# Attention: the query's row sums of squares by transposes and ScalarE, in place of products with a column of ones

## The chip, the cores and the metric

One Trainium2 chip, one of its cores. The core has TensorE (PE, with its weight loads on a row of their own, PEld), VectorE (DVE), ScalarE (ACT), GpSimd (POOL) and SyncE (SP, which issues transfers). The engines run side by side, each through its own list of instructions in order, and meet at semaphores. The metric is the device time of one execution in microseconds (us), lower is better. SBUF is the on-chip memory that all engines read, PSUM the eight banks into which TensorE writes its products.

## The reference, cut to what matters

Four layers follow one another: an attention, a feed-forward layer, a second attention with many heads, and a layer of experts. The change lies in the second attention, which is this (4 sequences of 512 rows, 16 query heads of 128, 4 key and value heads):

```
q = (hidden_states @ Wq).reshape(B, S, N_HEADS, HEAD_DIM)
k = (encoder_hidden_states @ Wk).reshape(B, S_enc, N_KV_HEADS, HEAD_DIM)
v = (encoder_hidden_states @ Wv).reshape(B, S_enc, N_KV_HEADS, HEAD_DIM)
q = rms_norm(q, q_norm_w)        # w * x * rsqrt(mean(x*x) + eps), over the 128 of a head
k = rms_norm(k, k_norm_w)
...
scores = jnp.einsum('bqhd,bkhd->bhqk', q, k) * scale
probs = jax.nn.softmax(scores, axis=-1)
out = jnp.einsum('bhqk,bkhd->bqhd', probs, v)
out = out.reshape(B, S, N_HEADS * HEAD_DIM)
return out @ Wo
```

What the change touches is the mean of x*x over a head's 128 values, for each of the 512 rows of a query head.

## The kernel before

The kernel runs the layers as stages: `stage_context`, `stage_ffn`, `stage_attention`, `stage_experts`. Products are made in three passes of split numbers (`three_pass`, L109 to L111): each operand is a high part and a low remainder.

`stage_attention` (L1031) runs 16 iterations, one for each pair of a sequence and a key head; an iteration serves four query heads, each in four tiles of 128 query rows. So there are 64 query heads, and 16 steps `u` to an iteration, four to a head. Each engine has its own function `step(it, u)`, which lists by hand what that engine issues in that step; the order on an engine is the order of these lines. Steps are counted so that on the same step number the engines work on different tiles: in step `u` TensorE transposes the probabilities of tile `u` (`turn`, L1577), weighs the values with earlier ones (`weigh_values`, L1591) and makes the scores of tile `u + 3` (`scores`, L1550); VectorE takes the maximum of the scores of tile `u + 2` (`maximum`) and normalises the probabilities of tile `u + 1` (`normalise`); ScalarE copies the transposed probabilities of tile `u` out of PSUM (`transposed_hi`, writing `pt_hi`) and makes the exponentials of tile `u + 2` (`exp`).

The next head's query is made a head ahead. In the last of a head's four steps (`u % 4 == 3`) TensorE projects it into the bank `p_q` (`query`, L1527), with the 128 values of the head on the partitions and the 512 query rows along the bank. In the following step (`u % 4 == 0`, called the first step here) ScalarE makes the high part `q_hi` from that bank (L1356) and then its squares `q_sq` (L1359), and VectorE makes the remainder `q_lo` (L1421), which waits for both. In the second step (`u % 4 == 1`) TensorE makes the sums (`square_sums`, L1542): four products of a 128x128 tile of squares with a column of ones, written over the first four columns of `p_q`, so that they wait until `q_lo` has read the bank. VectorE reads the four columns (`read_sums`, L1424, tile `q_ms`), and GpSimd raises them to a power (`query_scale`, L1267, tile `q_rs`), which the maximum of the next head's first tile needs on VectorE (`shift`, L1434).

The same bank `p_q` also takes the output projection of an earlier pair of heads (`project`, L1605), in the second and the third step of each head. So in the second step `project` waits on TensorE for the semaphore `ms_read`, that is, until `read_sums` has run (L1646). VectorE adds that projection to `x` (`add`, L1465).

In the first twelve iterations the stage also merges expert weights (a product `delta` and a few VectorE and GpSimd operations to a head); in the last three the routing of the first sequences to the experts is put between.

The lines that set the order around the change on TensorE:

```
if u % 2 == 0 and (at := home(it, u - 3, U)):
    weigh_values(*at)
if at := home(it, u, U):
    turn(...)
if u % 2 == 1 and (at := home(it, u - 3, U)):
    weigh_values(*at)
if u % TT == 1 and (at := query_head(it, u - 2)):
    square_sums(*at)
if at := home(it, u + 3, U):
    scores(*at)
```

Of the kernel before, what the change touches and what calls it, by code (L numbers as in the profile page):

```python
# [18 lines left out]
ACT = mybir.ActivationFunctionType  # L19
AX = mybir.AxisListType  # L20

P = 128
B, S, D = 4, 512, 512
KT = D // P
TT = S // P
# [3 lines left out]
NH, G, DH = 16, 4, 128  # L29
HG = NH // G  # L30
# [1000 lines left out]
def stage_attention(K, wq, wo, q_norm_w, keys, values, gup, down, lora_a, lora_b, split, gate, row_space):  # L1031
# [5 lines left out]
    with ExitStack() as ctx:  # L1037
# [11 lines left out]
        k_in = sb("k_in", [P, 2, 2, S], F32R)  # L1049
        v_in = sb("v_in", [P, TT, 2, DH], F32R)  # L1050
        q_hi, q_lo = sb("q_hi", [P, 2, S], F32R), sb("q_lo", [P, 2, S], F32R)
        q_sq = sb("q_sq", [P, S])
        q_ms = sb("q_ms", [P, 2, TT])
        q_rs = sb("q_rs", [P, 2, TT])
        neg_max = sb("neg_max", [P, U])
# [23 lines left out]
        values_in = [Signal(K, f"a_values_in{n}", unit=16) for n in range(2)]  # L1079
        ones_made = Signal(K, "a_ones_made")  # L1080
        q_made = Signal(K, "a_q_product", per=HG)
        q_squared = Signal(K, "a_q_squared", per=HG)
        q_hi_made = Signal(K, "a_q_hi", per=HG)
        q_lo_made = Signal(K, "a_q_lo", per=HG)
        ms_made = Signal(K, "a_q_square_sums", per=HG)
# [37 lines left out]
        def home(it, n, per):  # L1123

            if isinstance(it, int) and not 0 <= it * per + n < ITS * per:
                return None
            return it + n // per if n // per else it, n % per

        def query_head(it, u):

            return home(it, (u + 5) // TT, HG)
# [214 lines left out]
        def _(act):  # L1346
# [5 lines left out]
            def split_query(it, h):  # L1352
                act.wait_ge(q_made.sem, q_made.at(h, it))
                if s_made.given((h - 1) * TT - 1, it):
                    act.wait_ge(s_made.sem, s_made.at((h - 1) * TT - 1, it))
                act.activation(q_hi[:, h % 2, :], p_q[:, :], ACT.Copy, scale=qw[:, 0:1]).then_inc(q_hi_made.sem, 1)  # L1356
                if ms_made.given(h - 1, it):
                    act.wait_ge(ms_made.sem, ms_made.at(h - 1, it))
                act.activation(q_sq[:, :], p_q[:, :], ACT.Square).then_inc(q_squared.sem, 1)  # L1359

            def exp(it, u):
                act.wait_ge(bias_made.sem, bias_made.at(u, it))
# [19 lines left out]
            def step(it, u):  # L1382
                if u % TT == 2 and (at := home(it, (u - 6) // TT, HG)):
                    head_out(*at)
                if u % TT == 0 and (at := query_head(it, u - 1)):
                    split_query(*at)
                if at := home(it, u, U):
                    transposed_hi(*at)
                if at := home(it, u + 2, U):
                    exp(*at)  # L1390
                for b, v in routed(it, u):
                    if v in NORM:
                        route.scalar_norm(act, b, NORM[v])
                    if v in TURN:
                        route.scalar_copy(act, b, TURN[v], p_t[0])
                    if v == EXP_AT:
                        route.scalar_exp(act, b)
# [13 lines left out]
        def _(dve):  # L1411
# [5 lines left out]

            def split_query(it, h):
                dve.wait_ge(q_hi_made.sem, q_hi_made.at(h, it))
                dve.wait_ge(q_squared.sem, q_squared.at(h, it))  # L1420
                dve.scalar_tensor_tensor(q_lo[:, h % 2, :], p_q[:, :], qw[:, 0:1], f32(q_hi[:, h % 2, :]),  # L1421
                                         ALU.mult, ALU.subtract).then_inc(q_lo_made.sem, 1)

            def read_sums(it, h):  # L1424
                dve.wait_ge(ms_made.sem, ms_made.at(h, it))
                dve.tensor_scalar(q_ms[:, h % 2, :], p_q[:, 0:TT], DH * RMS_EPS, None,  # L1426
                                  ALU.add).then_inc(ms_read.sem, 1)

            def maximum(it, u):
# [93 lines left out]
        def _(pe):  # L1523
# [15 lines left out]
                                     K.xt_hi[:, k, cols], K.xt_lo[:, k, cols], k == 0, k == KT - 1)  # L1539
                ins.then_inc(q_made.sem, 1)  # L1540

            def square_sums(it, h):  # L1542
                pe.wait_ge(q_squared.sem, q_squared.at(h, it))
                pe.wait_ge(q_lo_made.sem, q_lo_made.at(h, it))
                for t in range(TT):
                    ins = pe.matmul(p_q[:, t:t + 1], q_sq[:, t * P:(t + 1) * P], ones[:, :],
                                    start=True, stop=True)
                ins.then_inc(ms_made.sem, 1)

            def scores(it, u):  # L1550
                h, qt = divmod(u, TT)
# [67 lines left out]
            def step(it, u, late=None, opened=False):  # L1619
# [3 lines left out]
                    turn(*at, merged=late is not None and u > 0 or opened and u == 0)  # L1623
                if u % 2 == 1 and (at := home(it, u - 3, U)):
                    weigh_values(*at)
                if u % TT == 1 and (at := query_head(it, u - 2)):
                    square_sums(*at)
                if at := home(it, u + 3, U):
                    scores(*at)
                for b, v in routed(it, u):  # L1630
                    if b == 0 and v == GATE_AT - 1:
                        pe.wait_ge(exp_made.sem, exp_made.at(U - 1, MITS))
                        route.tensor_gate(pe, r_bank)
                    if v in TURN:
                        if pt_lo_made.given(u - 1, it) and u - 1 < U:
                            pe.wait_ge(pt_lo_made.sem, pt_lo_made.at(u - 1, it))
                        route.tensor_turn(pe, b, TURN[v], p_t[0])
                    if v in LOGITS:
                        if b == 0 and LOGITS[v] == 0:
                            pe.wait_ge(route.gate_steps.sem, route.gate_steps.at(0))  # L1640
                        route.tensor_logits(pe, b, LOGITS[v], r_bank)
                    if v == RANK_AT:
                        route.tensor_rank(pe, b, r_bank)
# [769 lines left out]
```

## Time and profile before

| | |
|---|---|
| time, median of 3 runs | 1784.97 us (1782.06 to 1785.19) |
| the profiled execution's own time | 1788.91 us |
| its span in the trace | 1787.1 us |
| TensorE busy | 1556.5 us, 87% of the span |
| VectorE busy | 1158.3 us, 65% |
| ScalarE busy | 767.4 us, 43% |
| GpSimd busy | 519.0 us, 29% |
| attention stage in the trace | from about 560 to about 1490 us |

The share of the whole span is a mean over stages. In the attention stage TensorE is busy without a gap in most stretches, and a head takes 14.0 us. A busy TensorE row can hide waits, since the ends of matmuls are modelled: the distance from one start to the next tells what an instruction really takes there.

### The profile page before, as it was taken

The page shows a single profiled execution, that of the slowest core. Times are in us where ns is not written, and L with a number is a line of the kernel's source. Part 1 is how long each engine was busy: PE and PEld are TensorE (multiplying, and loading weights), DVE is VectorE, ACT ScalarE, POOL GpSimd, SP SyncE. Part 2 cuts the span into 40 slices and gives each one's busy share as a digit, 9 for nine tenths or more (in the row PEclk, how much of TensorE's full clock was granted, in tenths as well). Part 3 has the DMA queues.
Part 4 walks back from the last instruction along what each step waited for, and adds up shares of the span by engine and source line. Part 5 has one row for each costly group of instructions (what it writes and reads, how often), then busy time and mean ns, then how long its engine had stood idle before and what let it go on. Part 6 is the DMA issues. An engine that isn't in the chain of part 4 may idle for free. (4 is left out here: it accounts for less than half of the span.)

```text
span 1787.1 us, 27570 instructions
## 1 busy us (share of the span) xinstructions
PE 1556.5 (87%) x8434; PEld 1318.9 (74%) x8434; DVE 1158.3 (65%) x2414; ACT 767.4 (43%) x1629; POOL 519.0 (29%) x485
## 2 busy tenths in 40 slices
PE   4577666999996999999999999999999996599970
PEld 3465554787785888888888888888888885488860
DVE  7678846744434877778777787777776785233324
ACT  3444425344432645455455455454555551133320
POOL 2687641201100422233222332223211323100006
PEclk8788887999997999999999999999999997699995
DMA  4331233799702132222322223222000104655718
GB/s 141 118 141 59 106 107 135 228 287 287 151 1 68 56 112 92 80 88 70 110 86 86 86 76 106 89 92 71 28 26 25 54 26 189 240 221 188 257 71 264
DMA packets 157117, 210.65 MB, mean 118 GB/s; under 512 B 9696, under 2 KB 102240, under 8 KB 154736
## 3 DMA queue, kind: packets, MB, share of 16 engines
q1 hardware_dynamic: 150768, 167.73, 29.1%
q0 software_dynamic: 6272, 41.95, 6.6%
q8 instruction: 42, 0.69, 0.2%
q14 instruction: 35, 0.29, 0.0%
HBM read 104.39 MB, written 105.25 MB: 117 GB/s over the span
## 5 line engine op out<-in xcount | busy, mean ns | idle before, releaser
L1365 ACT ACTIVATE prob<-p_s,a_bias,q_rs 128x512 f32<-128x512 f32 x256 | 199.0, 777 | 39.4 <-DVE a_bias L1438 38.9
L1373 ACT ACTIVATE pt_hi<-p_t 128x512 fp32r<-128x512 f32 x256 | 152.8, 597 | 72.4 <-PE p_t L1587 72.4
L1431 DVE TENSOR_REDUCE neg_max<-p_s 128x1 f32<-128x512 f32 x256 | 174.0, 680 | 3.1 <-PE p_s L111 2.7
L1452 DVE TENSOR_TENSOR pt_lo<-p_t,pt_hi 128x512 fp32r<-128x512 f32 x256 | 174.5, 682 | 0.3 <-ACT pt_hi L1373 0.3
L1269 POOL TENSOR_TENSOR q_rs<-q_ms,power 128x4 f32<-128x4 f32 x64 | 75.3, 1176 | 307.3 <-DVE q_ms L1426 307.3
L109 PE MATMUL p_o<-pt_hi,v_in 128*128 128x256 f32 x512 | 154.0, 301 | 1.1 <-issue 0.9
L1587 PE MATMUL p_t<-ident,prob 128*128 128x128 f32 x1024 | 153.8, 273 | 0.6 <-DVE prob L1447 0.5
L111 PE MATMUL p_o<-pt_hi,v_in 128*128 128x256 f32 x512 | 143.1, 279 | 0.0
L110 PE MATMUL p_o<-pt_lo,v_in 128*128 128x256 f32 x512 | 142.4, 278 | 0.0
L1587 PEld LDWEIGHTS p_t<-ident,prob 128*128 128x128 f32 x1024 | 122.7, 141 | 18.8 <-DVE prob L1447 1.8
L1421 DVE SCALAR_TENSOR_TENSOR q_lo<-p_q,qw,q_hi 128x512 fp32r<-128x512 f32 x64 | 48.0, 751 | 135.6 <-ACT q_sq L1359 135.6
L1447 DVE TENSOR_SCALAR prob<-prob,a_inv 128x512 f32<-128x512 f32 x256 | 127.4, 498 | 0.0
L1356 ACT ACTIVATE q_hi<-p_q,qw 128x512 fp32r<-128x512 f32 x64 | 44.1, 688 | 190.1 <-PE p_q L111 190.1
L1465 DVE SCALAR_TENSOR_TENSOR x<-p_q,gates,x 128x512 f32 (+1 forms) x128 | 96.0, 750 | 35.1 <-PE p_q L111 32.9
L109 PE MATMUL p_s<-k_in,q_hi 128*128 (+1 forms) x256 | 117.3, 458 | 0.0
L992 PE MATMUL p_h<-xt_hi,w1q 128*128 128x512 f32 (+1 forms) x256 | 103.9, 406 | 10.8 <-DVE w1q L867 10.8
L1004 PE MATMUL f_y<-w2q,h_hi 128*128 128x512 f32 x256 | 102.3, 400 | 8.4 <-DVE h_lo L892 8.4
L1301 POOL CAST m_hi<-m_raw 128x512 fp32r<-128x512 f32 x48 | 29.3, 611 | 270.3 <-DVE m_raw L1471 270.3
L109 PE MATMUL p_q<-wo_hi,o_hi 128*128 128x512 f32 x256 | 103.1, 403 | 5.1 <-DVE x L1465 3.7
L109 PE MATMUL p_q<-xt_hi,wq_hi 128*128 (+1 forms) x256 | 101.8, 398 | 3.3 <-DVE wq_lo L1414 3.1
L892 DVE TENSOR_TENSOR h_lo<-f_act,h_hi 128x512 fp32r<-128x512 f32 x64 | 48.0, 751 | 86.7 <-ACT h_hi L964 86.5
L111 PE MATMUL p_s<-k_in,q_lo 128*128 (+1 forms) x256 | 102.1, 399 | 0.0
(284 smaller groups left out, 4271.1 us busy)
## 6 DMA issues: line engine op xcount, KB each, us to landing
expert_rows<-f_zeros SPq DMA_DIRECT2D x16, 2304.0 KB, 19.4
e_w<-expert_weights POOLq DMA_DIRECT2D x8, 3072.0 KB, 12.1
expert_weights<-m_hi SPq DMA_DIRECT2D x48, 256.0 KB, 2.1
expert_weights<-m_raw SPq DMA_DIRECT2D x48, 256.0 KB, 2.3
normed_rows<-expert_rows SPq DMA_DIRECT2D x39, 256.0 KB, 5.4
expert_results<-e_y SPq DMA_DIRECT2D x39, 256.0 KB, 2.3
keys_split<-k_out SPq DMA_DIRECT2D x4, 2048.0 KB, 6.4
values_split<-v_out SPq DMA_DIRECT2D x4, 2048.0 KB, 11.3
```

Of the source, the lines that this page charges most:

```text
L109: pe.matmul(out, lhs_hi, rhs_hi, start=start, stop=False)
L110: pe.matmul(out, lhs_hi, rhs_lo, start=False, stop=False)
L111: return pe.matmul(out, lhs_lo, rhs_hi, start=False, stop=stop)
L992: pe.matmul(p_h[f % 2][:, :], w, K.xt_hi[:, k, cols], start=k == 0, stop=False)
L1004: pe.matmul(p_y[t][:, :], h_hi[:, f % 2, rows], w2q[:, f, :], start=f == 0, stop=False)
L1365: act.activation(prob[:, u % 4, :], score_bank(it, u)[:, :], ACT.Exp, bias=bias[:, u:u + 1], scale=q_rs[:, u // TT % 2, u % TT:u % TT + 1] ...
L1373: act.activation(pt_hi[:, u // 2 % 2, :, (u % 2) * P:(u % 2 + 1) * P], p_t[u % 2][:, :].rearrange("p (t n) -> p t n", t=TT), ACT.Copy).the ...
L1431: dve.tensor_reduce(neg_max[:, u:u + 1], score_bank(it, u)[:, :], AX.X, ALU.max, negate=True).then_inc(max_made.sem, 1)
L1447: dve.tensor_scalar(prob[:, u % 4, :], prob[:, u % 4, :], inv[:, u:u + 1], None, ALU.mult).then_inc(p_made.sem, 1)
L1452: dve.tensor_tensor(pt_lo[:, u // 2 % 2, :, (u % 2) * P:(u % 2 + 1) * P], p_t[u % 2][:, :].rearrange("p (t n) -> p t n", t=TT), f32(pt_hi[ ...
L1465: dve.scalar_tensor_tensor(xt, p_q[:, :], K.gates[:, 1:2], xt, ALU.mult, ALU.add).then_inc(y_added.sem, 1)
L1587: ins = pe.transpose(p_t[u % 2][:, t * P:(t + 1) * P], prob[:, u % 4, t * P:(t + 1) * P], K.ident[:, :])
```

## The change

The squares are no longer summed by TensorE. ScalarE now copies the query as it is out of the bank (tile `q_raw`, in place of the squares `q_sq`). TensorE transposes the four 128x128 tiles of `q_raw` back into the bank `p_q` (`turn_query`), so that the query rows lie on the partitions. ScalarE then squares each transposed tile and sums along the row in the same instruction (a new `square_sums`, with `accum_out` into `q_sum`); the squares themselves are written over `q_raw`. `read_sums` on VectorE takes the sums from `q_sum` in SBUF, no longer from the bank.

On TensorE the four transposes stand in the first step of a head, after the scores; the four products with ones stood in the second step, before the scores. They wait for the same two things, the copy (or the squares) and `q_lo`. On ScalarE the four squares stand in the second step, between `transposed_hi` and `exp`. The wait of `project` for `ms_read` stays where it was.

```diff
+            def square_sums(it, h):
+                act.wait_ge(q_turned.sem, q_turned.at(h, it))
+                if ms_read.given(h - 2, it):
+                    act.wait_ge(ms_read.sem, ms_read.at(h - 2, it))
+                for t in range(TT):
+                    cols = slice(t * P, (t + 1) * P)
+                    ins = act.activation(q_raw[:, cols], p_q[:, cols], ACT.Square, accum_out=q_sum[:, h % 2, t:t + 1])
+                ins.then_inc(ms_made.sem, 1)
...
-                act.activation(q_sq[:, :], p_q[:, :], ACT.Square).then_inc(q_squared.sem, 1)
+                act.activation(q_raw[:, :], p_q[:, :], ACT.Copy).then_inc(q_copied.sem, 1)
...
                 if at := home(it, u, U):
                     transposed_hi(*at)
+                if u % TT == 1 and (at := query_head(it, u - 2)):
+                    square_sums(*at)
                 if at := home(it, u + 2, U):
                     exp(*at)
...
             def read_sums(it, h):
                 dve.wait_ge(ms_made.sem, ms_made.at(h, it))
-                dve.tensor_scalar(q_ms[:, h % 2, :], p_q[:, 0:TT], DH * RMS_EPS, None,
+                dve.tensor_scalar(q_ms[:, h % 2, :], q_sum[:, h % 2, :], DH * RMS_EPS, None,
...
-            def square_sums(it, h):
-                pe.wait_ge(q_squared.sem, q_squared.at(h, it))
+            def turn_query(it, h):
+                pe.wait_ge(q_copied.sem, q_copied.at(h, it))
                 pe.wait_ge(q_lo_made.sem, q_lo_made.at(h, it))
                 for t in range(TT):
-                    ins = pe.matmul(p_q[:, t:t + 1], q_sq[:, t * P:(t + 1) * P], ones[:, :],
-                                    start=True, stop=True)
-                ins.then_inc(ms_made.sem, 1)
+                    cols = slice(t * P, (t + 1) * P)
+                    ins = pe.transpose(p_q[:, cols], q_raw[:, cols], K.ident[:, :])
+                ins.then_inc(q_turned.sem, 1)
...
-                if u % TT == 1 and (at := query_head(it, u - 2)):
-                    square_sums(*at)
                 if at := home(it, u + 3, U):
                     scores(*at)
+                if u % TT == 0 and (at := query_head(it, u - 1)):
+                    turn_query(*at)
```

What TensorE issues in the second step of a head in the loop before the change, from the last products with the values (`p_o`) over the four sums (L1546, into `p_q`) and the scores (`p_s`) to the wait of the output projection:

```order
L109 MATMUL p_o<-pt_hi,v_in 128x256
L110 MATMUL p_o<-pt_lo,v_in 128x256
L111 MATMUL p_o<-pt_hi,v_in 128x256
L1543 REGISTER_ALU
L1546 MATMUL p_q<-a_ones,q_sq 128x1 [waits a_q_lo,a_q_squared]
L1546 MATMUL p_q<-a_ones,q_sq 128x1 x3
L109 MATMUL p_s<-k_in,q_hi 128x512 [waits a_q_lo,a_exp]
L110 MATMUL p_s<-k_in,q_hi 128x512
L111 MATMUL p_s<-k_in,q_lo 128x512
L1608 ISA [waits a_q_square_sums_read]
```

And TensorE after the change, from the scores of the first step over the transposes of the query (L1560) to the transposes of the probabilities (`p_t`, L1600) with which the second step begins:

```order
L109 MATMUL p_s<-k_in,q_hi 128x512 [waits a_exp]
L110 MATMUL p_s<-k_in,q_hi 128x512
L111 MATMUL p_s<-k_in,q_lo 128x512
L1556 REGISTER_ALU
L1560 MATMUL p_q<-ident,q_raw 128x128 [waits a_q_lo,a_q_copied]
L1560 MATMUL p_q<-ident,q_raw 128x128 x3
L1591 REGISTER_ALU
L1600 MATMUL p_t<-ident,prob 128x128 [waits a_pt_lo,a_probabilities]
L1600 MATMUL p_t<-ident,prob 128x128 x3
```

The instruction that waits for `q_lo` has moved ahead of the second step's transposes and products with the values; the second step now runs from those products straight into the scores and then to the wait for the sums.

ScalarE in the first and second step of a head after the change:

```order
L1358 ACTIVATE q_hi<-p_q,qw 128x512 [waits a_scores,a_q_product]
L1361 ACTIVATE q_raw<-p_q 128x512 [waits a_q_square_sums]
L1384 ACTIVATE pt_hi<-p_t 128x4x128 [waits a_heads_out,a_transposed]
L1373 REGISTER_ALU
L1376 ACTIVATE prob,a_total<-p_s,a_bias,q_rs 128x512 [waits a_transposed,a_bias_made]
L1384 ACTIVATE pt_hi<-p_t 128x4x128 [waits a_transposed]
L1369 ACTIVATE q_raw,q_sum<-p_q 128x128 [waits a_q_square_sums_read,a_q_transposed]
L1369 ACTIVATE q_raw,q_sum<-p_q 128x128 x3
L1373 REGISTER_ALU
L1376 ACTIVATE prob,a_total<-p_s,a_bias,q_rs 128x512 [waits a_transposed,a_bias_made]
```

The four squares with row sums are new there and stand behind the second step's copy of the transposed probabilities; the instruction ahead of them (L1361) was the squares of the whole bank.

## Rows read from the trace of the kernel before

**Rows 1.** The page: busy time of each engine, share, instructions.
```profile
PE 1556.5 (87%) x8434; PEld 1318.9 (74%) x8434; DVE 1158.3 (65%) x2414; ACT 767.4 (43%) x1629; POOL 519.0 (29%) x485
```
**Rows 2.** Windows, four heads: engines' busy us (instructions), PEclk, DMA share, GB/s.
```profile
896.00:952.00 56.00, 56.00 (x342) 49.02 (x341) 43.92 (x105) 28.08 (x61) 13.08 (x12) 1.00 0.23 78
```
**Rows 3.** Timeline of PE, one head: start, us, engine, line, operation, tiles.
```profile
907.70 0.39 PE L111 MATMUL p_q<-xt_hi,wq_lo 128*128 x1
...
909.54 0.40 PE L111 MATMUL p_s<-k_in,q_lo 128*128 x1
909.78 0.60 PE L1587 MATMUL p_t<-ident,prob 128*128 128x128 f32 x4
910.13 0.36 PE L109 MATMUL p_o<-pt_hi,v_in 128*128 128x256 f32 x1
...
910.90 0.95 PE L1546 MATMUL p_q<-a_ones,q_sq 128*128 128x1 f32 x8
911.71 0.48 PE L109 MATMUL p_s<-k_in,q_hi 128*128 x1
...
912.49 0.39 PE L109 MATMUL p_q<-wo_hi,o_hi 128*128 128x512 f32 x1
...
914.59 0.60 PE L1587 MATMUL p_t<-ident,prob 128*128 128x128 f32 x4
...
921.70 0.39 PE L111 MATMUL p_q<-xt_hi,wq_lo 128*128 x1
```
**Rows 4.** Timeline of DVE, the same head and the next's first operation.
```profile
909.49 0.75 DVE L1421 SCALAR_TENSOR_TENSOR q_lo<-p_q,qw,q_hi 128x512 fp32r<-128x512 f32 x1 [2.08 <-ACT q_sq L1359]
...
911.88 0.16 DVE L1426 TENSOR_SCALAR q_ms<-p_q 128x4 f32<-128x4 f32 x1 [0.26 <-PE p_q L1546]
911.96 0.48 DVE L1447 TENSOR_SCALAR prob<-prob,a_inv 128x512 f32<-128x512 f32 x1
...
923.40 0.75 DVE L1421 SCALAR_TENSOR_TENSOR q_lo<-p_q,qw,q_hi 128x512 fp32r<-128x512 f32 x1 [2.06 <-ACT q_sq L1359]
```
**Rows 5.** Timeline of ACT, the same head.
```profile
908.21 0.69 ACT L1356 ACTIVATE q_hi<-p_q,qw 128x512 fp32r<-128x512 f32 x1 [3.10 <-PE p_q L111]
908.80 0.59 ACT L1359 ACTIVATE q_sq<-p_q 128x512 f32<-128x512 f32 x1
909.35 0.60 ACT L1373 ACTIVATE pt_hi<-p_t 128x512 fp32r<-128x512 f32 x1
909.84 0.77 ACT L1365 ACTIVATE prob<-p_s,a_bias,q_rs 128x512 f32<-128x512 f32 x1
```
**Rows 6.** Timeline: transposes on PE and the copy that ACT waits for.
```profile
903.12 0.60 PE L1587 MATMUL p_t<-ident,prob 128*128 128x128 f32 x4
...
903.76 0.60 ACT L1373 ACTIVATE pt_hi<-p_t 128x512 fp32r<-128x512 f32 x1 [1.04 <-PE p_t L1587]
```
**Rows 7.** Timeline of ACT in the context stage: four squares with row sums.
```profile
133.41 0.28 ACT L308 ACTIVATE k_sq<-p_key 128x128 f32<-128x128 f32 x1 [2.27 <-PE p_key L111]
133.58 0.19 ACT L308 ACTIVATION_READ_ACCUMULATOR k_sq<-p_key 128x1 f32 x1
133.67 0.27 ACT L308 ACTIVATE k_sq<-p_key 128x128 f32<-128x128 f32 x1
...
134.33 0.22 ACT L308 ACTIVATION_READ_ACCUMULATOR k_sq<-p_key 128x1 f32 x1
```
**Rows 8.** Timeline in a routing stretch: the output projection waits for the sums.
```profile
1395.39 0.15 DVE L1426 TENSOR_SCALAR q_ms<-p_q 128x4 f32<-128x4 f32 x1
...
1395.60 0.50 PE L109 MATMUL p_q<-wo_hi,o_hi 128*128 128x512 f32 x1 [0.62 <-DVE q_ms L1426]
...
1395.93 0.39 PE L110 MATMUL p_q<-wo_lo,o_hi 128*128 128x512 f32 x1
```
**Rows 9.** Windows of 10 us, columns as in rows 2.
```profile
320.00:330.00 10.00, 8.73 (x37) 6.56 (x36) 8.72 (x11) 3.32 (x6) 0.00 (x0) 1.00 0.51 166
...
570.00:580.00 10.00, 9.42 (x34) 7.86 (x35) 4.01 (x12) 2.82 (x6) 1.01 (x1) 0.66 0.52 162
```

More of the change, by code:

```diff
@@ L1051, in stage_attention @@
         q_hi, q_lo = sb("q_hi", [P, 2, S], F32R), sb("q_lo", [P, 2, S], F32R)
-        q_sq = sb("q_sq", [P, S])
+        q_raw = sb("q_raw", [P, S])
+        q_sum = sb("q_sum", [P, 2, TT])
         q_ms = sb("q_ms", [P, 2, TT])
@@ L1081, in stage_attention @@
         q_made = Signal(K, "a_q_product", per=HG)
-        q_squared = Signal(K, "a_q_squared", per=HG)
+        q_copied = Signal(K, "a_q_copied", per=HG)
+        q_turned = Signal(K, "a_q_transposed", per=HG)
         q_hi_made = Signal(K, "a_q_hi", per=HG)
@@ L1419, in split_query @@
                 dve.wait_ge(q_hi_made.sem, q_hi_made.at(h, it))
-                dve.wait_ge(q_squared.sem, q_squared.at(h, it))
+                dve.wait_ge(q_copied.sem, q_copied.at(h, it))
                 dve.scalar_tensor_tensor(q_lo[:, h % 2, :], p_q[:, :], qw[:, 0:1], f32(q_hi[:, h % 2, :]),
```

## The prediction

> **What bounds the kernel now.** I read the page's busy times, then the windows by stage, then the timeline of single heads on TensorE, VectorE and ScalarE. They name TensorE as the busiest engine, 87% of the span [rows 1]. The window of four heads says more: TensorE has no idle time in it, at the full clock (1.00, the 2.4 GHz level), while VectorE works 43.92 and ScalarE 28.08 of 56 us [rows 2]. So in the attention stage every microsecond on TensorE's path is a microsecond of the kernel, and the other engines cost something only where TensorE waits for them. The path of one head is the distance from one query's last product to the next one's: 907.70 to 921.70, 14.00 us [rows 3]. There are 64 heads.
>
> I count one head from that start, 907.70, as zero. TensorE's starts before the change are then: transposes of the second step 2.08, products with the values 2.43, the four sums 3.20, scores 4.01, output projection 4.79 [rows 3]. On the others, `q_hi` runs from 0.51, the squares `q_sq` from 1.10 to 1.69, `q_lo` from 1.79 to 2.54 [rows 4, 5]; in the next head `q_lo` ends 2.45 after that query's last product [rows 3, 4], so I take 2.50. The sums wait for `q_lo` too, but they are issued at 3.20, when it is long done. This is what the reader is to see: the products ahead of the sums cover a chain of 2.5 us over ScalarE and VectorE.
>
> **The change part by part.** What goes: the sums took from 910.90 to the next start at 911.71, 0.81 us of TensorE [rows 3]. What comes there: four transposes of 128x128, the shape of those that the kernel has; these take 0.35 us from their start to the next one (909.78 to 910.13) [rows 3]. By work alone TensorE gains 0.46 us a head.
>
> The copy `q_raw` instead of the squares costs ScalarE the same, one pass over 128x512 of the bank: the plain copy `pt_hi` takes 0.60 us where the squares take 0.59 [rows 5]. `q_lo` therefore still ends at 2.50.
>
> The first new wait: the transposes of the query are ready to be issued after the scores of the first step, at 2.08, and need `q_lo`, at 2.50. What a wait costs on top is shown where the projection waits for the sums: `q_ms` ends at 1395.54, the product starts at 1395.60, and the next follows 0.33 us later [rows 8], where a product of that size otherwise takes 0.24 us (909.54 to 909.78) [rows 3]; I take 0.06 us to start and 0.10 us to get going again. So the transposes start at 2.56, a stall of 0.48 us, and the second step's own transposes at 2.56 + 0.35 + 0.10 = 3.01, not at 2.08. The wait is in order: behind it stand the second step's transposes, the products with the values and the scores, and the next `pt_hi` on ScalarE waits for those transposes. The chain starts and ends on TensorE (from the query's last product to its transposes), so no slack elsewhere can make it shorter.
>
> The second new wait: from 3.01 TensorE goes on with transposes (0.35), products with the values (0.77) and scores (0.78) [rows 3] and could start the projection at 4.91. It must wait for `read_sums`. That now goes over ScalarE: `pt_hi` of the second step comes 0.64 us after the start of its transposes when ScalarE is free (903.12 to 903.76) [rows 6], at 3.65; the next instruction follows 0.49 us later (909.35 to 909.84) [rows 5], so the squares start at 4.14. Four squares of 128x128 out of PSUM with row sums stand in the context stage: from 133.41 to 134.55, 1.14 us with the reads of the accumulator, one each 0.26 us [rows 7]. The sums are there at 5.28. VectorE starts 0.10 us later, as `q_lo` did behind the squares (909.39 to 909.49), and takes 0.16 us [rows 4, 5]: 5.54. TensorE starts at 5.60 and is going again as if from 5.70. Before, the projection started at 4.79. So a head becomes 0.91 us longer: 0.46 us of work saved, against 0.58 us for the first wait and 0.79 us for the second.
>
> For the squares the Trainium skill has another price: "ScalarE: Activation LUTs" (What ACT_TABLE_LOAD costs) gives an ACTIVATE with fixed scale and bias 186 ns + 0.833 ns an element, with 93 ns of overlap, an estimate of 0.89 us for four of 128. By that the sum would be 0.25 us less a head and the time about 1823 us; the rows have the same operation and shape with its accumulator reads, 1.14 us, and I keep those.
>
> What else moves hides itself. ScalarE's exponentials of the second step start about 1.2 us later, and VectorE's `normalise` behind `read_sums` starts at 5.46 instead of 4.26 (911.96) [rows 4]; TensorE needs those probabilities only behind the projection and the products with the values, which in the old time took from 912.49 to 914.59, 2.10 us [rows 3], so at about 7.8. VectorE's 2.08 us wait for the next head's squares [rows 4] takes up the rest. If that cover were gone, each further delay would fall on TensorE in full; I see none. GpSimd's `query_scale` and the transfers keep their places.
>
> How many heads: the first four heads have no projection in the second step, and nine lie in the routing stretch, where TensorE has other work between and where one projection already waits 0.62 us for a late VectorE [rows 8]. For these 13 anything from 0 to 0.91 us is possible; I take half. 51 x 0.91 + 13 x 0.455 = 46.4 + 5.9 = 52 us. The profiled execution took 1788.91 us, which makes 1841; it lies 4 us above the median of the runs, 1784.97, so the forecast for a median is 1837 us.
>
> **The rivals.** (a) The work counts and both waits are hidden: TensorE saves 0.46 us in each of 64 heads, 29 us, 1756 us. For it: TensorE has no idle time [rows 2]. Against it: it needs `q_lo` at 2.08 instead of 2.50 and the row sums 1.2 us earlier than my walk; it decides at the point where the projection starts before 4.79. The Trainium skill's "Perfetto Trace Analysis" (Identifying the Most-Contended Engine) says to optimise the engine with the highest occupancy first, which is TensorE here; by that rule the change gains, and rival (a) is what it would give.
>
> (b) Only the first wait shows, the sums come in time: the projection starts at 2.66 + 0.35 + 0.35 + 0.77 + 0.78 = 4.91, 0.12 us late; 64 x 0.12 = 8 us, 1793 us. For it: ScalarE is busy only half the time [rows 2]. Against it: the sums would have to be read 0.7 us sooner.
>
> (c) The four squares run one behind the other without overlap: 4 x (0.28 + 0.20) = 1.92 us [rows 7], 0.78 us more, so 1.69 us a head, and with the same count of 57.5 heads 97 us, 1882 us. Against it: in the rows each starts 0.26 us behind the last.
>
> (d) The two waits bring TensorE's clock down to 1.2 GHz between them. Then transposes, products with the values and scores take twice as long there, 0.70 + 0.70 + 1.54 + 1.56 us from 2.66, and the projection starts at 7.16, 2.4 us late: 136 us, 1921 us. For it: the window of 570 to 580 us, with waits at the stage's begin, shows a granted clock of 0.66 [rows 9]. Against it: a stretch of the layer before, with TensorE busy for 8.73 of 10 us, runs at 1.00 [rows 9], and a head with the new waits would be busy for 13.5 of 14.9 us.
>
> **How the numbers follow.** My forecast gets 0.80, (a) 0.06, (b) 0.07, (c) 0.04, (d) 0.03. Within the forecast the unsure term is what a wait costs beyond the release, 0.16 us twice a head: at nothing, a head loses 0.59 us and the time is 1819; at twice as much, 1.23 us and 1856. The thirteen odd heads add 6 us either way. I give 1817 to 1858, which leaves out the rivals. About 0.2%, 3.6 us, can be told from no change here: faster by more is (a), 0.06; within it a part of (b), 0.02; slower is the rest, 0.92.
>
> **What would show it right or wrong.** Right: a head takes about 14.9 us; in the waits, TensorE waits for `q_lo` before the query's transposes about 0.5 us in nearly each head, and for `q_ms` before the projection about 0.7 us; the four transposes take 0.35 us, the squares 1.14 us; the clock stays at 1.00. Wrong: heads of 13.5 us (a), a projection that waits for nothing (b), squares of 1.9 us (c), a clock below 1.00 inside the stage (d), or a new wait of TensorE for `prob`, which I have not counted.

## The result and the profile after

The changed kernel takes 1848.69 us (1845.98 to 1849.41) against 1784.92 us (1782.06 to 1785.19) for the kernel before: a ratio of 1.0358 (95% interval 1.034 to 1.0376), 63.8 us slower. The forecast was 1837 us, 52 us slower, with a range of 1817 to 1858. The profiled execution took 1849.41 us with a span of 1847.6 us, 60.5 us more than before.

The page's busy times after the change, which answer to [rows 1]:

```profile
PE 1559.2 (84%) x8178; PEld 1286.4 (70%) x8178; DVE 1159.6 (63%) x2414; ACT 835.5 (45%) x2141; POOL 518.5 (28%) x485
```

TensorE has 256 instructions fewer, and is busy for a smaller share. ScalarE has 512 more (a square and a read of the accumulator, four times in 64 heads) and 68 us more work. The window that answers to [rows 2]:

```profile
896.00:952.00 56.00, 51.75 (x301) 43.18 (x300) 40.00 (x97) 30.52 (x88) 12.30 (x12) 1.00 0.24 79
```

TensorE had no idle time there before. Now 4.25 of 56 us are idle, at the same full clock. What it waits for stands in the waits of TensorE over the attention stage (in total, times, longest; us):

```profile
PE p_q L109 <- DVE q_ms L1439: 35.5, 56, 0.9
PE p_q L1560 <- DVE q_lo L1434: 26.4, 64, 2.3
```

The first is the output projection waiting for the row sums, in 56 heads; the second the query's transposes waiting for `q_lo`, in all 64. Together they are 62 us of idle time, where the kernel before had 4.3 us for the same two. Idle time is less than the delay, since the modelled ends of TensorE's rows reach into the waits. One head shows how it comes about. TensorE, with the rows that answer to [rows 3] (`q_ms` is now L1439, the transposes L1560):

```profile
945.95 0.39 PE L111 MATMUL p_q<-xt_hi,wq_lo 128*128 x1
...
947.81 0.40 PE L111 MATMUL p_s<-k_in,q_lo 128*128 x1
948.55 0.63 PE L1560 MATMUL p_q<-ident,q_raw 128*128 128x128 f32 x4 [0.34 <-DVE q_lo L1434]
949.01 0.60 PE L1600 MATMUL p_t<-ident,prob 128*128 128x128 f32 x4
949.37 0.36 PE L109 MATMUL p_o<-pt_hi,v_in 128*128 128x256 f32 x1
...
950.17 0.39 PE L109 MATMUL p_s<-k_in,q_hi 128*128 x1
...
951.86 0.49 PE L109 MATMUL p_q<-wo_hi,o_hi 128*128 128x512 f32 x1 [0.83 <-DVE q_ms L1439]
952.19 0.40 PE L110 MATMUL p_q<-wo_lo,o_hi 128*128 128x512 f32 x1
...
961.22 0.39 PE L111 MATMUL p_q<-xt_hi,wq_lo 128*128 x1
```

ScalarE in the same head, answering to [rows 5]:

```profile
949.65 0.60 ACT L1384 ACTIVATE pt_hi<-p_t 128x512 fp32r<-128x512 f32 x1 [0.75 <-PE p_t L1600]
950.14 0.27 ACT L1369 ACTIVATE q_raw<-p_q 128x128 f32<-128x128 f32 x1
950.30 0.20 ACT L1369 ACTIVATION_READ_ACCUMULATOR q_raw<-p_q 128x1 f32 x1
950.39 0.28 ACT L1369 ACTIVATE q_raw<-p_q 128x128 f32<-128x128 f32 x1
...
951.05 0.23 ACT L1369 ACTIVATION_READ_ACCUMULATOR q_raw<-p_q 128x1 f32 x1
```

VectorE in the same head and `q_ms` of the next one, answering to [rows 4]:

```profile
947.65 0.75 DVE L1434 SCALAR_TENSOR_TENSOR q_lo<-p_q,qw,q_hi 128x512 fp32r<-128x512 f32 x1 [2.06 <-ACT q_raw L1361]
...
951.31 0.17 DVE L1439 TENSOR_SCALAR q_ms<-q_sum 128x4 f32<-128x4 f32 x1 [1.52 <-ACT q_raw L1369]
...
966.59 0.17 DVE L1439 TENSOR_SCALAR q_ms<-q_sum 128x4 f32<-128x4 f32 x1 [1.52 <-ACT q_raw L1369]
```

The chain is to be read across the three: `q_lo` ends at 948.40, the transposes start at 948.55 (the scores alone would have let them start near 948.04), `pt_hi` and the four squares run from 949.65 to 951.28, `q_ms` to 951.48, and only then comes the projection, at 951.86 (the scores alone would have let it start near 950.86). From start to start the two delays are thus 0.51 and 1.00 us, where the rows show 0.34 and 0.83 us of idle time. This head takes 15.27 us from 945.95 to 961.22, where [rows 3] have 14.00.

Over the whole stage, taking each head from one query's last product to the next one's, in both traces: 45 heads of the loops (a head in them takes 14.03 us before and 15.14 after, as a mean) lose 49.9 us; six heads written out behind the loops lose 5.0 (five of them by about 0.98); the four at the start of the stage and the eight in the routing stretch lose 6.6 in all. The sum is 61.5 us, and the span grew by 60.5.

### The profile page after: what moved, and what is told of

The parts are those of the page before. It is cut to its first block and busy times, and to the rows that moved or that the text cites. A ratio compares the mean times of both kernels' runs of the same rounds, so it can differ in the third digit from the quotient of the medians.

```text
span 1847.6 us, 27632 instructions
## 1 busy us (share of the span) xinstructions
PE 1559.2 (84%) x8178; PEld 1286.4 (70%) x8178; DVE 1159.6 (63%) x2414; ACT 835.5 (45%) x2141; POOL 518.5 (28%) x485
## 5 line engine op out<-in xcount | busy, mean ns | idle before, releaser
L1600 PE MATMUL p_t<-ident,prob 128*128 128x128 f32 x1024 | 153.9, 273 | 3.5 <-DVE prob L1460 3.4
L109 PE MATMUL p_q<-wo_hi,o_hi 128*128 128x512 f32 x256 | 108.2, 423 | 39.5 <-DVE q_ms L1439 35.5
L1600 PEld LDWEIGHTS p_t<-ident,prob 128*128 128x128 f32 x1024 | 120.6, 140 | 15.0 <-DVE prob L1460 5.6
L109 PE MATMUL p_s<-k_in,q_hi 128*128 (+1 forms) x256 | 112.1, 438 | 0.0
L960 ACT ACTIVATE f_act<-p_h,b_c 128x512 f32<-128x512 f32 x64 | 44.1, 689 | 127.5 <-PE p_h L993 127.5
```

The source lines that it names most:

```text
L109: pe.matmul(out, lhs_hi, rhs_hi, start=start, stop=False)
L1600: ins = pe.transpose(p_t[u % 2][:, t * P:(t + 1) * P], prob[:, u % 4, t * P:(t + 1) * P], K.ident[:, :])
```

## The experiments

The theory was the prediction's: two new waits, `q_lo` before the transposes and the row sums before the projection, cost more than the saved work. Rivals were that the added work itself costs the time, or that only one of the waits does. The first four runs take the waits apart. Each ratio is against runs of the kernel before that were taken with that experiment; their medians lie between 1784.98 and 1786.63 us.

**The transposes back in the second step**, where the products with ones stood. Only the second wait should be left.

```diff
+                if u % TT == 1 and (at := query_head(it, u - 2)):
+                    turn_query(*at)
                 if at := home(it, u + 3, U):
                     scores(*at)
-                if u % TT == 0 and (at := query_head(it, u - 1)):
-                    turn_query(*at)
```

> The changed kernel with the query's transposes put back into the second step, behind the products with the values, where the products with ones stood. Theory of the two waits: TensorE no longer waits for q_lo (0.34 us in the trace of the changed kernel, 0.58 with the restart), but the row sums then end at about 5.0 us after the query's last product instead of 5.28, so the projection still waits for q_ms and starts about 0.25 us a head sooner than in the changed kernel: about 1834 us (1828 to 1842). Rival, the wait for q_lo is what costs and the sums come in time: 0.58 us a head, about 1815 us. Rival, neither wait but ScalarE's and TensorE's added work costs: no change, 1849 us.

Measured: 1825.23 us, ratio 1.0214 (1.0197 to 1.0231). TensorE's waits in this run:

```profile
PE p_q L109 <- DVE q_ms L1439: 50.2, 60, 1.2
...
PE p_q L1560 <- DVE q_lo L1434: 2.9, 2, 2.3
```

The wait for `q_lo` is gone, as in the kernel before, and the wait for `q_ms` rose from 35.5 to 50.2 us, since the projection is now ready sooner after the transposes. The idle time thus fell by 9 us, and the time by 23. The starts tell where the rest comes from. TensorE, ScalarE and VectorE in one head, whose query's last product starts at 937.70:

```profile
940.95 0.60 PE L1560 MATMUL p_q<-ident,q_raw 128*128 128x128 f32 x4
...
943.30 0.49 PE L109 MATMUL p_q<-wo_hi,o_hi 128*128 128x512 f32 x1 [1.04 <-DVE q_ms L1439]
```

```profile
941.59 0.28 ACT L1369 ACTIVATE q_raw<-p_q 128x128 f32<-128x128 f32 x1 [0.45 <-PE p_q L1560]
```

```profile
942.76 0.17 DVE L1439 TENSOR_SCALAR q_ms<-q_sum 128x4 f32<-128x4 f32 x1 [1.22 <-ACT q_raw L1369]
```

The squares start 3.89 us after that product, and in the changed kernel's head 4.19 (945.95 to 950.14); `q_ms` ends at 5.23 instead of 5.53, and the projection starts at 5.60 instead of 5.91. So the whole chain is about 0.3 us earlier, and the heads of the loops take 14.81 us instead of 15.14. The run came out 9 us under the expected value and under its range (1828 to 1842).

**The squares ahead of the copy of the transposed probabilities** on ScalarE, with the transposes where the change puts them.

```diff
-                if at := home(it, u, U):
-                    transposed_hi(*at)
                 if u % TT == 1 and (at := query_head(it, u - 2)):
                     square_sums(*at)
+                if at := home(it, u, U):
+                    transposed_hi(*at)
```

> The changed kernel with ScalarE's four squares ahead of the second step's copy pt_hi instead of behind it; nothing else moves, ScalarE does the same work. Theory of the two waits: the squares start at about 3.26 us after the query's last product, the sums are read at about 4.7, before TensorE is ready for the projection at 4.92; the second wait is gone, 0.8 to 1.0 us a head: about 1797 us (1790 to 1808), what is left above the kernel before being the first wait. Rival, ScalarE's added work or the transposes cost by themselves: 1849 us as before. Rival, the later pt_hi starts a new wait of TensorE for the transposed probabilities: 1820 us or more.

Measured: 1795.38 us, ratio 1.005 (1.0034 to 1.0067), as expected. This swap of two lines on ScalarE is worth 53 of the 64 us. The wait for `q_ms` has all but gone, and the one for `q_lo` stayed:

```profile
PE p_q L1560 <- DVE q_lo L1434: 26.3, 64, 2.3
...
PE p_q L109 <- DVE q_ms L1439: 1.2, 2, 0.7
```

**The projection waits for the squares, not for VectorE's reading of them.** The row sums lie in SBUF, so the bank is free as soon as ScalarE is done.

```diff
-                        pe.wait_ge(ms_read.sem, ms_read.at(head[1], head[0]))
+                        pe.wait_ge(ms_made.sem, ms_made.at(head[1], head[0]))
```

> The changed kernel, with the output projection waiting for ScalarE's squares to have read the bank instead of for VectorE's reading of the sums, which no longer touches the bank. Theory of the two waits: the link over VectorE (0.10 us to start and 0.17 us of q_ms) leaves TensorE's chain, about 0.25 us a head: about 1834 us (1829 to 1840). Rival, the projection is late for another reason than the row sums: 1849 us.

Measured: 1833.82 us, ratio 1.0264 (1.0246 to 1.0281), as expected: 15 us are what VectorE's step adds to the second wait.

**The same wait, put behind the projection's other waits.** In the trace after, the time from the end of `q_ms` to the projection is not the same in every head of the loops: in the head shown it is 0.38 us (951.48 to 951.86), and in the next, where `q_ms` ends at 966.76, only 0.13 us:

```profile
966.89 0.50 PE L109 MATMUL p_q<-wo_hi,o_hi 128*128 128x512 f32 x1 [0.58 <-DVE q_ms L1439]
```

In the loops the projection computes its other waits in registers, behind the wait for the sums. The edit puts that wait last:

```diff
-            def project(it, n):
+            def project(it, n, head=None):
...
+                if head:
+                    pe.wait_ge(ms_read.sem, ms_read.at(head[1], head[0]))
...
-                    if u % TT == 1 and (head := query_head(it, u - 2)):
-                        pe.wait_ge(ms_read.sem, ms_read.at(head[1], head[0]))
-                    project(*at)
+                    project(*at, query_head(it, u - 2) if u % TT == 1 else None)
```

> The changed kernel with the projection's wait for q_ms put behind its other waits, directly ahead of its first product; the same semaphores and the same work. In the loops the trace shows 0.13 to 0.37 us from the end of q_ms to the product, in the written-out iterations 0.05 us. Theory that the waits behind the late one (which in the loops are made from registers and are issued one by one only after it) are the part that was missing in the forecast: 0.1 to 0.2 us a head in some 45 heads, about 1841 us (1837 to 1845). Rival, the part comes from elsewhere: 1849 us.

Measured: 1843.59 us, ratio 1.0321 (1.0301 to 1.0341). In the 45 heads of the loops of this run the gap is now 0.14 to 0.15 us, for instance from the end of `q_ms` at 919.12 to 919.26. First VectorE, then TensorE:

```profile
918.95 0.17 DVE L1439 TENSOR_SCALAR q_ms<-q_sum 128x4 f32<-128x4 f32 x1 [1.52 <-ACT q_raw L1369]
```

```profile
919.26 0.47 PE L109 MATMUL p_q<-wo_hi,o_hi 128*128 128x512 f32 x1 [0.60 <-DVE q_ms L1439]
```

So what stands behind a late wait costs up to 0.24 us a head; as the last wait it costs 0.14 us. Which of the instructions behind it costs how much was not separated, and their place is not all of it: in five of the changed kernel's 45 heads in the loops the gap is only 0.05 us, and in this run it is 0.14 to 0.15 there, too. The gain is 5 us in the medians, with intervals that touch (1.0341 and 1.034), and 3.8 us over the heads of the loops in the two traces.

**More squares without anyone waiting.** To the kernel before, four squares with row sums were added on ScalarE in each head, one after the other, into tiles that nobody reads.

```diff
+        q_more = sb("q_more", [P, P], mybir.dt.bfloat16)
+        q_sum = sb("q_sum", [P, 2, TT])
...
+                for t in range(TT):
+                    cols = slice(t * P, (t + 1) * P)
+                    if more.given(h * TT + t - 1, it):
+                        act.wait_ge(more.sem, more.at(h * TT + t - 1, it))
+                    act.activation(q_more[:, :], f32(q_hi[:, h % 2, cols]), ACT.Square,
+                                   accum_out=q_sum[:, h % 2, t:t + 1]).then_inc(more.sem, 1)
```

> The kernel before, with four squares of 128x128 with row sums added on ScalarE in the second step, behind the copy pt_hi, on other data (the query's high part), into tiles that nobody reads; each waits for the one before. So ScalarE has at least the work that the change adds there, and nobody waits for its result. Theory of the two waits: the work alone costs nothing, 1785 us (1782 to 1790). Rival, ScalarE's added work costs by itself (by its delay of the exponentials, over 1 us a head): 1805 us or more.

Measured: 1793.57 us, ratio 1.0044 (1.0028 to 1.0061), between what the theory and what the rival allowed: too little for the rival (the squares delay the exponentials and those TensorE), and yet not nothing. No frequent new wait of TensorE shows. What is longer is the products with the values themselves, also where ScalarE has nothing extra to do: a head takes 14.11 us. That led to the next pair.

**A tile that nobody uses.** The row sums' tile has 32 bytes to a partition and was allocated ahead of the probabilities and their transposed parts, so it moved their addresses. Here the kernel before gets only such a tile, and no instruction:

```diff
+        unused = sb("unused", [P, 2, TT])
```

> The kernel before with one tile more in SBUF, 32 bytes to a partition, that nothing reads or writes; it stands where the tile of the row sums stands in the changed kernel, so that the tiles allocated behind it (the probabilities and their transposed parts among them) lie 32 bytes further on. No instruction is added. Theory (the place of those tiles slows TensorE's products with the values by about 0.1 us a head): 1793 us, 1791 to 1795, the steps from one product with the values to the next longer as in the run with extra squares. Rival (the extra work on ScalarE and VectorE slowed them): no change, 1785 to 1787 us.

Measured: 1789.75 us, ratio 1.0022 (1.0013 to 1.0031). TensorE in one head of that run (the sums are L1547 here):

```profile
911.21 0.37 PE L109 MATMUL p_o<-pt_hi,v_in 128*128 128x256 f32 x1
...
912.01 0.95 PE L1547 MATMUL p_q<-a_ones,q_sq 128*128 128x1 f32 x8
```

The products with the values take 0.80 us, where [rows 3] have 0.77 (910.13 to 910.90), and a head 14.11 us, as in the run with more squares, though nothing was added. So the tile's place slows these products, and the extra work of ScalarE does not. The time lies between theory and rival: 4 us more, where 8 were expected. That fits the heads, which are 0.10 us longer as a mean of the 45 in the loops (14.12 against 14.03), 4.3 us in all. The run with more squares took 4 us more again; the intervals of the two runs overlap.

**The row sums' tile last**, the counterpart in the changed kernel:

```diff
-        q_sum = sb("q_sum", [P, 2, TT])
...
+        q_sum = sb("q_sum", [P, 2, TT])
```

> The changed kernel with the tile of the row sums allocated behind the stage's other tiles, so that these lie where they lay before the change. Instructions and waits stay as they are. Theory (the tiles' place costs about 0.1 us in each of 64 heads): 1842 us, 1840 to 1844, heads about 0.1 us shorter. Rival (the place doesn't matter): 1849 us as the changed kernel.

Measured: 1845.8 us, ratio 1.034 (1.0326 to 1.0354), against 1.0358 (1.034 to 1.0376) for the changed kernel. The intervals overlap, so that alone decides nothing. The heads of this run are 0.01 to 0.03 us shorter than those of the changed kernel: a group of products with the values in the second step takes 0.76 to 0.80 us instead of 0.79 to 0.81, but the projection behind it still starts only when the sums are there. In the changed kernel the tile's place is therefore a small part of the loss.

**No sums at all.** The kernel before without its four products; in their place VectorE reads four columns of the squares, so this run leaves out the row sums themselves.

```diff
-                if ms_made.given(h - 1, it):
-                    act.wait_ge(ms_made.sem, ms_made.at(h - 1, it))
+                if ms_read.given(h - 1, it):
+                    act.wait_ge(ms_read.sem, ms_read.at(h - 1, it))
...
-                dve.wait_ge(ms_made.sem, ms_made.at(h, it))
-                dve.tensor_scalar(q_ms[:, h % 2, :], p_q[:, 0:TT], DH * RMS_EPS, None,
+                dve.wait_ge(q_squared.sem, q_squared.at(h, it))
+                dve.tensor_scalar(q_ms[:, h % 2, :], q_sq[:, 0:TT], DH * RMS_EPS, None,
...
-                if u % TT == 1 and (at := query_head(it, u - 2)):
-                    square_sums(*at)
```

> The kernel before without the four products with a column of ones: left out is the sum of squares, the numbers read in its place are four columns of the squares; the waits stay by way of the squares. It prices the work that the change takes from TensorE. Theory: each of 64 heads gets 0.81 us shorter, since TensorE is never idle there: about 1733 us (1728 to 1742). Rival, the row's time of the products hides something else (a wait that comes back): 1760 us or more.

Measured: 1747.82 us, ratio 0.9787 (0.9771 to 0.9804). The products removed are 0.81 us in 64 heads, 52 us; about 38 of these came, more than the rival allowed and less than the theory. TensorE and, behind it, VectorE:

```profile
890.88 0.39 PE L111 MATMUL p_q<-xt_hi,wq_lo 128*128 x1
...
895.02 0.49 PE L109 MATMUL p_q<-wo_hi,o_hi 128*128 128x512 f32 x1
```

```profile
894.65 0.16 DVE L1438 TENSOR_TENSOR a_bias<-neg_max,q_rs 128x1 f32<-128x1 f32 x1
894.73 0.16 DVE L1426 TENSOR_SCALAR q_ms<-q_sq 128x4 f32<-128x4 f32 x1
```

The squares are long made, but VectorE comes to `read_sums` only behind the maximum and the bias; it ends at 894.89, 4.01 us after the query's last product, and the projection starts at 4.14, where without a wait 4.79 - 0.81 = 3.98 would have been possible. Even sums that cost nothing are held by VectorE's place for reading them.

**Both waits shortened.** The transposes stand behind those of the probabilities in the second step, the squares first on ScalarE, the projection waits for the squares (the last two as in the runs above, and left out here):

```diff
                 if at := home(it, u, U):
                     turn(...)
+                if u % TT == 1 and (at := query_head(it, u - 2)):
+                    turn_query(*at)
```

> The changed kernel with the query's transposes behind the second step's own transposes, the squares ahead of the copy pt_hi, and the projection waiting for the squares. Theory of the two waits: the transposes become ready at 2.43 us and start at 2.6, a wait of 0.17 us and the restart; squares end at about 4.4, the projection starts at about 4.65 instead of 4.79: 0.1 to 0.2 us a head gained against the kernel before, less 0.1 us for the slower products: about 1780 us (1774 to 1787). Rival, as for the version with the transposes between the values' products: over 1790 us.

Measured: 1781.97 us, ratio 0.9976 (0.9964 to 0.9987): the loss is gone. No wait for the row sums is among TensorE's longer ones, and `q_lo` shows as before the change. But the waits are only hidden behind the modelled ends of the rows ahead of them. TensorE, VectorE and ScalarE in one head:

```profile
920.27 0.60 PE L1600 MATMUL p_t<-ident,prob 128*128 128x128 f32 x4
920.77 0.63 PE L1560 MATMUL p_q<-ident,q_raw 128*128 128x128 f32 x4
...
922.43 0.40 PE L111 MATMUL p_s<-k_in,q_lo 128*128 x1
922.96 0.49 PE L109 MATMUL p_q<-wo_hi,o_hi 128*128 128x512 f32 x1
```

```profile
919.88 0.75 DVE L1434 SCALAR_TENSOR_TENSOR q_lo<-p_q,qw,q_hi 128x512 fp32r<-128x512 f32 x1 [2.06 <-ACT q_raw L1361]
```

```profile
922.36 0.22 ACT L1369 ACTIVATION_READ_ACCUMULATOR q_raw<-p_q 128x1 f32 x1
```

The query's transposes follow the others after 0.50 us and not after 0.35, since `q_lo` ends at 920.63. The projection follows the last product of the scores after 0.53 us and not after 0.24, since the squares end at 922.58; over the heads of the loops it is 0.23 to 0.56. So a head of the loops takes 14.03 us as a mean, as before the change: what is left of the waits, with the restarts and the slower products with the values, still takes the saved work.

**The transposes between the two halves of the products with the values**, so that ScalarE's copy and squares run beside the second half, and the projection's first part moved behind the products with the values of the third step:

```diff
+                    if between and t % 2 == 0:
+                        turn_query(*between)
...
+                if u % TT == 2 and (at := projected(it, u - 1)):
+                    if head := query_head(it, u - 3):
+                        pe.wait_ge(ms_made.sem, ms_made.at(head[1], head[0]))
+                    project(*at)
...
-                if u % TT in (1, 2) and (at := projected(it, u)):
-                    if u % TT == 1 and (head := query_head(it, u - 2)):
-                        pe.wait_ge(ms_read.sem, ms_read.at(head[1], head[0]))
+                if u % TT == 2 and (at := projected(it, u)):
```

> A version of the changed kernel meant to have neither wait: the query's transposes stand between the two halves of the second step's products with the values (at about 2.8 us after the query's last product, when q_lo is done), and the output projection of the second step is issued behind the products with the values of the third step and waits for the squares, not for q_ms. Theory of the two waits: the squares end at about 4.6 us, the projection is ready at 4.95, nothing waits, a head keeps the work saved, 0.46 us, less about 0.1 us by which the other products are slower in the changed kernel's trace: about 1763 us (1755 to 1772). Rival, the change's other costs remain wherever it stands: over 1785 us.

Measured: 1774.49 us, ratio 0.994 (0.9923 to 0.9956), faster than both kernels, if 11 us behind what was expected and outside the range (1755 to 1772). The same with the row sums' tile last:

> The version with the query's transposes between the halves of the products with the values, with the tile of the row sums allocated behind the stage's other tiles. Theory (the tiles' place): 6 us less than that version, 1768 us, 1765 to 1772, so faster than the kernel before by about 1%. Rival (the place doesn't matter): 1774 us.

Measured: 1767.98 us (1767.54 to 1768.67), ratio 0.9904 (0.9889 to 0.992), as expected: 6.5 us less with the tile last. The traces show only a part of that, 3.9 us between the two profiled executions, 1.7 of them in the heads of the loops (13.80 and 13.76 us as a mean). TensorE in one head of this run:

```profile
913.85 0.36 PE L109 MATMUL p_o<-pt_hi,v_in 128*128 128x256 f32 x1
...
914.28 0.60 PE L1560 MATMUL p_q<-ident,q_raw 128*128 128x128 f32 x4
914.64 0.36 PE L109 MATMUL p_o<-pt_hi,v_in 128*128 128x256 f32 x1
...
915.77 0.28 PE L109 MATMUL p_o<-pt_hi,v_in 128*128 128x256 f32 x1
...
916.48 0.46 PE L109 MATMUL p_q<-wo_hi,o_hi 128*128 128x512 f32 x1
```

The transposes take 0.36 us between the halves and wait for nothing; ScalarE squares from 914.92 on, beside TensorE's products.

**The moved projection alone**, in the kernel before, with its products with ones:

> The kernel before, sums by products with ones, with only the output projection's first part moved on TensorE: from behind the scores of a head's second step to behind the products with the values that follow it in the third step, as in the two versions with the transposes between the products with the values. Theory (in the kernel before that projection waits for nothing, so its place is worth nothing, and what those two versions gain is the cheaper work on TensorE): 1785 us, 1781 to 1789. Rival (their gain comes from the moved projection): 1768 to 1775 us.

Measured: 1794.49 us, ratio 1.0046 (1.0033 to 1.006): neither what the theory nor what the rival said. The projection's first part starts 0.7 us later, and VectorE adds it to `x` later, too, which the second part in the same bank waits for. VectorE, then TensorE:

```profile
916.41 0.75 DVE L1465 SCALAR_TENSOR_TENSOR x<-p_q,gates,x 128x512 f32 x1 [1.16 <-PE p_q L111]
```

```profile
911.53 0.36 PE L109 MATMUL p_o<-pt_hi,v_in 128*128 128x256 f32 x1
...
913.90 0.28 PE L109 MATMUL p_o<-pt_hi,v_in 128*128 128x256 f32 x1
...
917.21 0.50 PE L109 MATMUL p_q<-wo_hi,o_hi 128*128 128x512 f32 x1
```

The addition ends at 917.16, and the product starts at 917.21. So the move costs 9.5 us, and the version above wins in spite of it: between 1794.49 and 1767.98 lie 26.5 us, and between the heads of the loops 0.39 us (14.15 and 13.76). The saved work of the prediction, 0.46 us in 64 heads, is 29 us. One stretch of TensorE, from the second step's products with the values to the start of the next ones, shows it: 2.37 us here (911.53 to 913.90) and 1.92 there (913.85 to 915.77), 0.45 us less.

## Why the prediction came out as it did

**The mechanism held, the sum was 12 us short.** Both waits are there. Taking away the first gave 1825 us, the second 1795, and shortening both 1782. Of the 12 us, 8.5 lie in the spans, which grew by 60.5 us and not by 52. The other 3 lie in the step from a profiled run to a median: the forecast took off 4 us, and the changed kernel's profiled run was only 0.7 us above its median.

- Work: the transposes start 0.46 us before what follows them, the expected 0.35 and a restart of 0.10 (948.55 to 949.01).
- First wait: expected at 2.56 us after the query's last product, found at 2.60 to 2.69. From the end of `q_lo` to the start lie 0.15 us (948.40 to 948.55) and not the 0.06 of [rows 8].
- Squares: 1.14 us from 950.14 to 951.28, the price of [rows 7]. `q_ms` ends at 5.53 to 5.62; 5.54 was forecast. That it fits so well is in part luck: the squares start at 4.19 to 4.28 and not at 4.14, and VectorE starts 0.03 us behind them (951.28 to 951.31) and not 0.10. The Trainium skill, "ScalarE: Activation LUTs" (What ACT_TABLE_LOAD costs), gives a price for an ACTIVATE from which 0.89 us was estimated for four; here the trace does not agree, each starting 0.25 us behind the last with the accumulator's read between.
- The step that failed is "TensorE starts at 5.60 and is going again as if from 5.70". In most heads of the loops the projection starts at 5.66, 5.76, 5.86 or 5.91, by the head's place in its iteration, 5.78 as a mean of the 45: the term for a wait, 0.06 us to start, was taken from one row outside the loops, and is 0.13 to 0.41 us in 40 of these heads, where other waits stand behind it (0.05 in the other five, as in the heads written out). From there to the head's end it takes 9.36 us instead of 9.31. That is 0.23 us a head, of which 0.03 was in the mean head before, too (14.03 and not 14.00): for 45 heads the prediction's 0.91 us became 1.11.
- The odd heads: half of the loss was taken for 13 of them, 5.9 us; the four first and the eight in the routing stretch lost 6.6 us. The half was a guess, and it came near by luck.
- What was said to hide itself did: the exponentials and `normalise` moved, and no frequent wait of TensorE for `prob` came up (six, 3.4 us in all, in the stage's first heads).

**The rivals.** (a) Work alone counting, 1756 us: fell, though not for want of value, since the version with the transposes between the two halves is 26.5 us faster than the kernel before with its projection moved to the same place. The Trainium skill's "Perfetto Trace Analysis" (Identifying the Most-Contended Engine) says to optimise the most-contended engine first; here the trace shows TensorE relieved of work and the kernel 3.6% slower. A gain came only where the chain beside it is covered. (b) Only the first wait, 1793 us: fell; it is what the run with the squares first shows, 1795 us. (c) Squares one behind the other, 1.92 us: they take 1.14. (d) A lower clock: the window has 1.00.

## What to carry to other kernels

Work taken from the busiest engine is worth its time only if the engine does not have to wait for the other engines' part of it: follow the chain across the engines, and look which unrelated instruction stands ahead of it in each one's order; here exchanging two lines on an engine that was busy less than half the time decided 53 of 64 us. Price a wait from rows of the same kind of code, and look at what stands behind the wait that comes last: putting that wait behind the others gave 5 us here, if with intervals that touch. An idle column without a wait does not mean that nothing waits: compare the distance from one start to the next with the same instructions elsewhere. When a shared bank is used twice, moving the first use later also moves its reader and with it the second use.

## What was not expected of the hardware

A tile of 32 bytes to a partition that nothing touches, allocated ahead of the operands, lengthened TensorE's products with the values: 0.80 instead of 0.77 us for a group of six, 14.12 instead of 14.03 us for a head of the loops, 1.0022 (1.0013 to 1.0031) in the kernel before. With the row sums' tile last the fastest version was 6.5 us faster, of which the heads of the loops show 1.7. Only these places were tried; which property of the address decides stays open.
